# A second buffer for the state-space convolution weights, and the next layer's weights built in pieces on GpSimd

### What does this kernel compute?

```python
def mamba_block(x, ip_w, cw, cb, xp_w, dtp_w, dtp_b, A_log, Dp, op_w):
    xz = jnp.einsum('bsd,ed->bse', x, ip_w)
    xi, z = jnp.split(xz, 2, axis=-1)
    xt = xi.transpose(0, 2, 1)
    conv = jax.lax.conv_general_dilated(xt, cw[:, None, :], (1,), [(DC_ - 1, 0)], feature_group_count=DI_) + cb[:, None]
    xi = jax.nn.silu(conv.transpose(0, 2, 1))
    ...
    dt = jax.nn.softplus(jnp.einsum('bsr,er->bse', dt, dtp_w) + dtp_b)
    A = -jnp.exp(A_log)
    dA = jnp.exp(dt[..., None] * A)
    dBu = dt[..., None] * Bm[:, :, None, :] * xi[..., None]

    def step(h, t):
        da, dbu, c = t
        h = da * h + dbu
        return (h, jnp.einsum('bes,bs->be', h, c))
    ...
    y = ys.transpose(1, 0, 2) + xi * Dp
    y = y * jax.nn.silu(z)
    return jnp.einsum('bse,de->bsd', y, op_w)
for l in range(L_):
    h = h + mamba_block(rmsnorm(h, norm_w[l]), ...)
```

### Which lines change?

`conv_w` keeps the weights of even layers; odd layers use `wf1`, which holds the weights of a feed-forward block before and after the state-space block, and whose second load therefore moves behind the last convolution. The fold becomes ten instructions: four taps of 256 columns, four halves of the rates of 256 columns, two diagonals of 128 columns. For layer 0 they stand in a row as before. For the next layers they stand in slot 6 of the turns of the layer before: a half of the rates in turn 0, a tap and a diagonal in turns 1 and 2, a tap in turns 3 and 4, a half of the rates in turns 5, 6 and 7.

```diff
+FOLD_SLOT = 6
...
-                    if left == 2 and new_layer is not None:
-                        new_layer(l + 1)
...
+        def conv_weights(l):
+
+            return wf1[:].rearrange("p (k c) -> p k c", k=CONV) if l % 2 else conv_w[:]
...
-                    pe.wait_ge(s["fold"], l + 1)
-                    convolve(0, range(2))
+                    pe.wait_ge(s["fold"], CONV * (l + 1))
+                    convolve(l, 0, range(2))
...
-                        pe.wait_ge(s["rate"], ahead[1] + 1)
+                        pe.wait_ge(s["built"], 6 * ahead[1] + 6)
...
-            def fold(l, first=False):
-
-                if not first:
-                    pool.wait_ge(s["conv"], l * 2 * BATCH)
...
+            def fold_taps(l, k):
+
                 pool.wait_ge(s["raw"], l * 32 + 32)
-                nc.gpsimd.tensor_tensor(conv_w[:], raw_taps, raw_w.unsqueeze(1).to_broadcast([P, CONV, 2 * P]), ALU.mult).then_inc(s["fold"], 1)
+                if l >= 2:
+                    pool.wait_ge(s["conv"], (l - 1) * 2 * BATCH)
+                nc.gpsimd.tensor_tensor(conv_weights(l)[:, k, :], raw_taps[:, k, :], raw_w, ALU.mult).then_inc(s["fold"], 1)
+
+            def fold_skip(l, i):
+                if l >= 2:
+                    pool.wait_ge(s["yfull"], (l - 1) * BATCH * STATES // 2 + HDEEP // 2)
+                nc.gpsimd.tensor_tensor(skip[:, l % 2, i, :], ident[:], layer_vector(l, V_D + i).to_broadcast([P, P]), ALU.mult).then_inc(s["built"], 1)
+
+            def fold_rate(l, i, j):
                 if l >= 2:
                     pool.wait_ge(s["dtfull"], (l - 1) * BATCH * STATES)
...
+                nc.gpsimd.tensor_tensor(rate[:, l % 2, i, 256 * j:256 * (j + 1)].rearrange("p (j n) -> p j n", n=STATES), rep[:, 16 * j:16 * (j + 1), :],
+                                        nega[:, (2 * l + i) * STATES:(2 * l + i + 1) * STATES].unsqueeze(1).to_broadcast([P, 16, STATES]), ALU.mult).then_inc(s["built"], 1)
+
+            def fold_ahead(l, b):
+
+                if 1 <= b <= 4:
+                    fold_taps(l, b - 1)
+                if 1 <= b <= 2:
+                    fold_skip(l, b - 1)
+                if b in (0, 5, 6, 7):
+                    k = max(b - 4, 0)
+                    fold_rate(l, k // 2, k % 2)
...
                         if n == 3:
                             gate_factor(g, p)
+                        if n == FOLD_SLOT and l + 1 < LAYERS:
+                            fold_ahead(l + 1, g % BATCH)
...
-            sp.wait_ge(*resid_done(ff0))
-            for dst, n in ((wf1, "wf1_3"), (wf2, "wf2_3")):
-                sp.dma_start(dst[:], ins[n]).then_inc(ld["ff3"], 16)
...
+            sp.wait_ge(mb["conv"], ALL * 2)
+            for dst, n in ((wf1, "wf1_3"), (wf2, "wf2_3")):
+                sp.dma_start(dst[:], ins[n]).then_inc(ld["ff3"], 16)
```

More of the change, by code:

```diff
@@ L142, in program @@
             ph[n] = dict(k=4 * k, ready=(ln["done"], 4 * k + 4), bank=0 if n in ("ln02", "ln32") else 4, **ln)
-        mb = phase("mamba", "pre_full pre_e pre_l pre_s pre_t pre_done raw w_z w_x w_o fold built rate diag nega0 nega "
+        mb = phase("mamba", "pre_full pre_e pre_l pre_s pre_t pre_done raw w_z w_x w_o fold built nega0 nega "
                             "sq xw ms lnv rs hn conv cv xr xe xl xs xi z_full z zr ze zl zg zs xd_full x96 bfull bev cfull cev "
@@ L873, in slot_of, with mamba_loop @@
             return resid[:, bass.ds(b, 1), :].rearrange("p a t -> p (a t)")
-        def mamba_loop(eng, front, states, start, new_layer=None):
+        def mamba_loop(eng, front, states, start):
             def turn(l, b, parity, left):
@@ L922, in mamba_tensor, with convolve @@
             nc.tensor.matmul(ps[:, 7, :], pre2[:], B["pe"], start=True, stop=True).then_inc(s["pre_full"], 1)
-            def convolve(i, taps):
+            def convolve(l, i, taps):
                 for k in taps:
-                    mm = nc.tensor.matmul(ps_front, conv_w[:, k, i * P:(i + 1) * P], B["hn"][:, k:k + SEQ], start=(k == 0), stop=(k == CONV - 1))
+                    mm = nc.tensor.matmul(ps_front, conv_weights(l)[:, k, i * P:(i + 1) * P], B["hn"][:, k:k + SEQ], start=(k == 0), stop=(k == CONV - 1))
                 if k == CONV - 1:
@@ L938, in front @@
                     pe.wait_ge(s["hn"], g + 1)
-                    pe.wait_ge(s["fold"], l + 1)
-                    convolve(0, range(2))
+                    pe.wait_ge(s["fold"], CONV * (l + 1))
+                    convolve(l, 0, range(2))
                 if n == 4:
-                    convolve(0, range(2, CONV))
+                    convolve(l, 0, range(2, CONV))
                 if n == 5:
                     pe.wait_ge(s["cv"], g * 2 + 1)
-                    convolve(1, range(2))
+                    convolve(l, 1, range(2))
                 if n == 6:
-                    convolve(1, range(2, CONV))
+                    convolve(l, 1, range(2, CONV))
                 if n in (7, 8):
@@ L998, in start @@
             def start():
-                pe.wait_ge(s["rate"], 1)
+                pe.wait_ge(s["built"], 6)
                 pe.wait_ge(s["dt"], 1)
@@ L1023, in reduce @@
                 if q == 0:
-                    pe.wait_ge(s["diag"], l + 1)
+                    pe.wait_ge(s["built"], 6 * l + 6)
                     pe.wait_ge(s["yg"], g * 2 + (i + 1))
@@ L1230, in fold @@
+            def fold_skip(l, i):
[3 more added lines that the diff above has]
+            def fold_rate(l, i, j):
                 if l >= 2:
                     pool.wait_ge(s["dtfull"], (l - 1) * BATCH * STATES)
-                    pool.wait_ge(s["yfull"], (l - 1) * BATCH * STATES // 2)
@@ L1233, in fold @@
[L1233 to L1237, removed]
@@ L1238, in fold @@
-                pool.wait_ge(s["built"], 4 * l + 4)
-                pool.sem_inc(s["rate"], 1)
-                pool.sem_inc(s["diag"], 1)
+                nc.gpsimd.tensor_tensor(rate[:, l % 2, i, 256 * j:256 * (j + 1)].rearrange("p (j n) -> p j n", n=STATES), rep[:, 16 * j:16 * (j + 1), :],
[8 more added lines that the diff above has]
+                    fold_rate(l, k // 2, k % 2)
@@ L1293, in mamba_pool @@
             pool.wait_ge(s["nega"], 1)
-            fold(0, first=True)
+            for k in range(CONV):
+                fold_taps(0, k)
+            for i in range(2):
+                fold_rate(0, i, 0)
+                fold_rate(0, i, 1)
+                fold_skip(0, i)
             pool.wait_ge(s["pre_done"], 4)
-            mamba_loop(pool, front, states, lambda: None, fold)
+            mamba_loop(pool, front, states, lambda: None)
         DONE = (mb["resid"], (LAYERS + 1) * BATCH)
@@ L1376, in _ @@
             for l in range(1, LAYERS):
-                sp.wait_ge(mb["fold"], l)
+                sp.wait_ge(mb["fold"], CONV * l)
                 raw_weights(l)
```

### What did one profiled run look like?

One profiled execution on the slowest core, in us unless ns is written; L12 is line 12 of the kernel. 1 busy time (PEld: TensorE's weight loads), 2 busy tenths in 40 slices (PEclk: granted clock), 3 DMA queues, 4 the chain that ended last, 5 costly groups with the idle time before them and its releaser, 6 DMA issues.

```text
span 2456.1 us, 36069 instructions
## 1 busy us (share of the span) xinstructions
PE 2196.3 (89%) x13420; PEld 1169.4 (48%) x13420; DVE 1942.2 (79%) x2251; ACT 1360.7 (55%) x2972; POOL 1432.6 (58%) x694
## 2 busy tenths in 40 slices
PE   8999989999678888888888888888887899999999
PEld 5666655565333333333333333333333466666457
DVE  5666657648279998999989999899999666666674
ACT  4555543433357666666757667576675355454333
POOL 2333323103268898888989888898988243344130
PEclk9999999999779999999999999999998899999999
DMA  3000020020000000000000000000000000000000
GB/s 126 1 1 1 1 79 1 1 80 1 11 1 1 1 1 7 14 1 1 1 7 14 1 1 1 7 3 1 1 1 1 1 1 1 1 1 1 1 1 18
DMA packets 9402, 24.17 MB, mean 10 GB/s; under 512 B 1360, under 2 KB 5808, under 8 KB 8208
## 3 DMA queue, kind: packets, MB, share of 16 engines
q1 hardware_dynamic: 9232, 21.87, 2.4%
HBM read 20.82 MB, written 1.05 MB: 9 GB/s over the span
## 4 chain that ended last, share of the span: by engine, by line
PE 48%; DVE 30%; issue 18%; ACT 2%; POOL 2%; DMA 0%; DVEq 0%; POOLq 0%; ACTq 0%
DVE ps L1206 13%; DVE arena L1211 8%; PE ps L359 6%; PE ps L342 6%; PE ps L383 5%; PE ps L370 5%; PE ps L615 4%; PE ps L927 3%; PE ps L995 3%; DVE arena L681 2%; PE ps L390 2%; DVE arena L679 2%; PE ps L347 2%; PE ps L578 2%; PE ps L590 2%
## 5 line engine op out<-in xcount | busy, mean ns | idle before, releaser
L1285 POOL TENSOR_TENSOR arena<-arena 128x1280 f32<-128x1280 f32 x256 | 757.5, 2964 | 138.8 <-DVE arena L1211 138.8
L1211 DVE TENSOR_TENSOR_SCAN arena<-arena,ps 128x640 f32<-128x640 f32 x512 | 761.0, 1486 | 17.7
L995 PE MATMUL ps<-arena,rep 32*128 32x320 f32 x2048 | 425.3, 492 | 149.4 <-DVE arena L1211 138.2
L1147 ACT ACTIVATE arena<-ps 128x638 f32<-128x638 f32 x512 | 358.6, 700 | 320.6 <-PE ps L987 309.0
L551 POOL TENSOR_TENSOR arena<-arena 128x1024 f32<-128x1024 f32 x128 | 242.4, 1894 | 425.0 <-DVE arena L486 425.0
L1206 DVE TENSOR_TENSOR ps<-ps,arena 128x640 f32<-128x640 f32 x512 | 415.3, 811 | 29.8 <-PE ps L995 29.1
L987 PE MATMUL ps<-arena,rate 32*128 32x320 f32 x2048 | 426.0, 493 | 4.2 <-POOL arena L1259 4.2
L262 DVE COPY arena<-ps 128x512 f32<-128x512 f32 x448 | 296.5, 684 | 117.6 <-PE ps L383 73.2
L445 ACT ACTIVATE arena<-ps,arena 128x256 f32<-128x256 f32 x512 | 236.0, 473 | 268.7 <-DVE arena L480 268.7
L259 ACT ACTIVATE arena<-ps 128x512 f32<-128x512 f32 (+2 forms) x416 | 222.3, 536 | 276.3 <-PE ps L595 111.0
L995 PEld LDWEIGHTS ps<-arena,rep 32*128 32x128 f32 x2048 | 158.0, 187 | 419.5 <-DVE arena L1211 338.0
(11 more groups left out here) (147 smaller groups left out, 3236.0 us busy)
## 6 DMA issues: line engine op xcount, KB each, us to landing
bq<-in_bq SPq DMA_DIRECT2D x5, 1024.0 KB, 7.2
bo<-in_bo SPq DMA_DIRECT2D x3, 1024.0 KB, 9.7
m<-in_mtaps SPq DMA_DIRECT2D x4, 512.0 KB, 4.6
resid<-in_x SPq DMA_DIRECT2D x4, 256.0 KB, 4.1
wk<-in_wk SPq DMA_DIRECT2D x2, 512.0 KB, 4.4
wv<-in_wv SPq DMA_DIRECT2D x2, 512.0 KB, 7.3
wo<-in_wo SPq DMA_DIRECT2D x2, 512.0 KB, 8.4
wf<-in_wf SPq DMA_DIRECT2D x2, 512.0 KB, 9.1
```

What stands on the lines that cost most here:

```text
L995: mm = nc.tensor.matmul(ps_u(n, k), rep[rows, q * 8:q * 8 + 8, :].rearrange("p e n -> p (e n)"), B["u"][rows, p, i, :], start=True, stop=True)
L1147: nc.scalar.activation(B["da"][:, n % DEEP, :, 1:SEQ], ps_dt_pair[:, :, 1:SEQ], ACT.Exp).then_inc(s["da"], 1)
L1211: nc.vector.tensor_tensor_scan(whole(B["h"], n % HDEEP), whole(B["da"], n % DEEP), ps_dbu(n), 0.0, ALU.mult, ALU.add).then_inc(s["h"], 1)
L1285: nc.gpsimd.tensor_tensor(both, both, B["csb"][:, p:p + 1, :].to_broadcast([P, 4, SEQ]), ALU.mult).then_inc(s["hc"], 2)
```

### How fast was the old version?

| | before |
|---|---|
| median of 3 runs | 2459.28 us |
| the profiled execution: its time | 2457.88 us |
| its span | 2456.1 us |
| busy TensorE / VectorE / ScalarE / GpSimd | 2196.3 / 1942.2 / 1360.7 / 1432.6 us |
| chain that ended last, by engine | PE 48%, DVE 30%, issue 18%, ACT 2%, POOL 2% |

### What did the forecast say?

VectorE sets the pace in ordinary turns, GpSimd's fold holds the chain at layer boundaries. Taking off 28 us for three boundaries and adding 2 us for slips and layer 0's pieces gave 2433 us, 8 times in 10 between 2427 and 2448 us.

### What happened to the run time?

Change in run time: -0.8%.

The changed kernel takes 2440.24 us (median of 4 runs, 2437.4 to 2441.51) where the kernel before took 2459.59 us beside it: a ratio of 0.992 with a 95% interval of 0.9903 to 0.9937. That is 19.35 us less.

A forecast was written before the change was run, and what follows sets the result against it.

The forecast's parts named there:

- this mechanism: At a layer boundary GpSimd's fold (954.94 to 960.44 us) delays norm and convolution; VectorE then idles 5.01 us for TensorE.
- the gap of 0.6 us ahead of GpSimd's multiply: GpSimd idles 0.60 us ahead of slot 7: a single piece fits, tap with diagonal sticks out some 0.4 us in six turns.
- the 0.59 us forecast: On GpSimd, one tap of the split fold was to take 2.35 / 4 = 0.59 us.
- That is 9.4 us a boundary, three times 28 us.: Layer boundaries: a layer takes 310.3 us, eight ordinary turns 300.9 us; the 9.4 us difference, at three boundaries, is saved.
- put back 2 us: GpSimd's turns: 2 us added for slips where pieces stick out and for layer 0's smaller pieces.
- The strongest way to the other side: Pieces shift GpSimd, making L1188 slow: 65 us over 24 turns (2496 us), or 16 us over six (2447 us); slower overall 0.07.

### Why was the prediction right, and where its sum was too large?

The prediction was faster, 2433 us with a range of 2427 to 2448 us; 2440.24 us were measured.

**The main cause.** GpSimd works through one stream in order, and the fold of 5.5 us stood in it at each layer boundary, ahead of the norm; TensorE stood in line for the convolution of that norm, and VectorE, which sets the pace, idled for TensorE: 5.01, 5.59 and 5.30 us at the three boundaries before, nothing for TensorE's spreads there in the trace after. The norm was held even a little longer than the fold lasted, since GpSimd also waited 0.32, 0.61 and 0.32 us for the fold's last instructions to finish; the first norm behind a fold, in the kernel before:

```profile
960.76 0.86 POOL L1268 TENSOR_TENSOR arena<-arena 128x320 f32<-128x320 f32 x1 [0.32 <-POOL skip L1237]
```

Put back at the boundary as ten pieces, with the second buffer kept, the same work brings the time back to 2460.94 us. The prediction had this mechanism, and the chain norm, convolution, VectorE holds in the trace: TensorE's idle time ahead of the convolution for the norm fell from 17.4 to 2.6 us, and the kernel that builds nothing for layers 1 to 3 has these 2.6 us too.

**Splitting mattered as much as moving.** The prediction counted on one piece at a time fitting into the gap of 0.6 us ahead of GpSimd's multiply. A piece takes 0.73 us instead of the 0.59 us forecast, a quarter of the columns in more than a quarter of the 2.35 us, but what sticks out disappears in the 0.34 us of idle time behind that multiply. A tap with a diagonal, 1.1 us, uses up all of that, a single piece a small part. In the first trace after, ordinary turns with pieces take 37.6 us like those before. With all ten pieces in one row of the fourth turn, away from the boundary, the kernel took 2464.15 us. With the four taps alone left at the boundary, as one buffer demands, it took 2452.0 us. These stand against 2459.91 us for the kernel before.

**The step that failed: "That is 9.4 us a boundary, three times 28 us."** The term is the price of a boundary, taken as what two layers of eight turns last beyond sixteen ordinary turns, halved, and counted for three boundaries. The mechanism was right, the size was too large. VectorE's timeline before at the other two boundaries shows the stall, and that L1188, a scalar-tensor-tensor of VectorE that belongs to the next sequence's front, is not slow there:

```profile
1278.23 0.83 DVE L1206 TENSOR_TENSOR ps<-ps,arena 128x640 f32<-128x640 f32 x1 [5.59 <-PE ps L995]
...
1304.81 0.80 DVE L1188 SCALAR_TENSOR_TENSOR arena<-arena 128x640 f32<-128x640 f32 x1
...
1586.22 0.83 DVE L1206 TENSOR_TENSOR ps<-ps,arena 128x640 f32<-128x640 f32 x1 [5.30 <-PE ps L995]
...
1612.45 0.80 DVE L1188 SCALAR_TENSOR_TENSOR arena<-arena 128x640 f32<-128x640 f32 x1
```

Of the three boundaries only the first has a slow L1188 behind it (3.53 us), and that turn took 5.8 us more than an ordinary one. The prediction put these 5.8 us down to the fold and, by taking the mean of two layers three times, counted them one and a half times, 8.7 us. One more turn in that period, with no boundary in it, took 38.54 us and was counted in the same way. The fold's own price stands in the three turns that hold it: 43.45, 44.37 and 43.74 us against 37.62 us, that is 5.8 + 6.75 + 6.1 = 18.7 us. Measured were 19.35 us, where the prediction took off 28 us and put back 2 us. That 2440 us still lies in its range is partly luck: the upper end left room for pieces that make L1188 slow (2447 us), and not for a smaller price of the boundary.

**The slow L1188 is not the fold's.** It is slow at this place in the trace after (3.30 us) and with no weights built for layers 1 to 3 at all (3.30 us). That turn took 43.42 us before, 40.75 us in the first trace after, and 43.42 us again with nothing built, so the 2.67 us between the two traces are not shown to come from the fold. TensorE's clock goes with them. Windows of the kernel before: time, length, busy time of TensorE, its weight loads, VectorE, ScalarE and GpSimd, then TensorE's granted clock as a share of full speed.

```profile
955.00:960.00 5.00, 0.82 (x8) 0.34 (x8) 4.93 (x5) 0.92 (x2) 5.00 (x4) 0.80 0.00 0
960.00:965.00 5.00, 3.33 (x12) 1.69 (x12) 0.29 (x1) 0.00 (x0) 4.68 (x5) 0.52 0.00 0
...
995.00:1000.00 5.00, 2.36 (x18) 0.81 (x18) 4.93 (x6) 1.89 (x5) 3.07 (x2) 0.89 0.00 0
1000.00:1005.00 5.00, 4.06 (x25) 1.62 (x19) 4.84 (x5) 1.55 (x3) 4.24 (x3) 0.50 0.00 0
1005.00:1010.00 5.00, 5.00 (x20) 2.29 (x21) 3.53 (x4) 0.82 (x3) 2.36 (x1) 0.58 0.00 0
```

TensorE was busy for 0.82 of 5 us while the fold ran, and its clock fell from 2.4 GHz to about 1.2 GHz (0.52); it was busy for 2.36 of 5 us behind the slow L1188, and the clock fell again (0.50), for longer. In the second dip VectorE waited 1.40 us for TensorE at 1008.16 us. In the trace after that dip was shorter (0.91 and 0.75 in the windows from 985 to 995 us), and VectorE's longest such wait in it was 0.17 us. With nothing built it was as long as before (0.88, 0.50 and 0.60 from 990 to 1005 us) and so was the wait. What sets its length was not settled.

**The rival.** The strongest way to the other side was that the pieces make L1188 slow in all of their 24 turns, or in the six with a tap and a diagonal (2447 us). The first trace after shows it slow in none of these six; a second trace of the same kernel and one with the pieces in another slot each show one slow instruction more (3.42 us), of 24 turns with pieces. The mechanism exists: with all pieces in one row it was slow each time, 0.83 us late for GpSimd's subtraction and 3.43 us long. In these traces single pieces seldom brought it about.

**What stays open.** With nothing built for the later layers the kernel took 2436.15 us, so all that the pieces still cost, which the prediction put at 2 us, lies between nothing and some 4 us; moving them to a larger gap of the turn changed nothing (2441.52 us). In every kernel this instruction is slow behind the first boundary, after 0.2 to 0.4 us of idle time on VectorE, and in the block's first turn; the traces do not show why there.

### What carries over to other kernels?

An engine with much idle time on the whole (GpSimd was busy for 58% of the span) can hold the chain for the length of one block of work that stands in its stream ahead of something urgent; split the block and put the pieces into gaps of the ordinary rounds, and look at the gap behind each for what sticks out. The second buffer was worth what it allowed to move; it removed no wait. Price a boundary from the rounds that contain it, each against an ordinary round, not from the mean of a long period: other slips in the period are multiplied along.

### What did the hardware show?

An order of less than 0.3 us decides which of two instructions pays. In ordinary turns VectorE's L1188, with both inputs in the scratch memory, starts first (948.22 us, 0.83 us long) and GpSimd's multiply takes longer; behind the first boundary GpSimd is first, and VectorE's instruction takes longer. GpSimd's multiply in the two cases, in the kernel before:

```profile
948.31 3.49 POOL L1285 TENSOR_TENSOR arena<-arena 128x1280 f32<-128x1280 f32 x1 [0.19 <-DVE arena L1211]
...
991.76 2.88 POOL L1285 TENSOR_TENSOR arena<-arena 128x1280 f32<-128x1280 f32 x1 [0.42 <-DVE arena L1211]
```

GpSimd loses 0.6 us when it is second, VectorE 2.7 us when it started 0.03 us later, at 991.79 us. The Trainium skill, page "SBUF — State Buffer", section "SBUF: two separate sides", says that a GpSimd instruction that reads SBUF and a VectorE instruction with two inputs in SBUF lock each other out of a shared pair of ports, and that whoever starts first holds it for the whole instruction. The trace agrees with that rule: VectorE's instruction ends 0.68 us after GpSimd's (991.79 + 3.53 against 991.76 + 2.88 us), not much less than the 0.83 us that it takes alone.

GpSimd's multiply of two inputs takes 2.35 us for 1024 columns, 0.73 us for 256 and 0.40 us for 128, so four taps that stand apart cost 0.6 us more in all (4 x 0.73 against 2.35 us).
